# Attention steps in groups of four, expert weights read from f32, spare SBUF and bf16 copies, and a slot table by matmuls

## What was changed

Attention: the work of one Q or K chunk is spread over every group of four steps (matmuls 0 to 3, 3 to 6, 6 to 8, then the norm sums). Eleven chunks instead of eight are computed ahead of the attention. The order of the key tiles within a query tile changes (`JORD`). WQ and WK have two buffers and are read from f32; the maxima for the bias come from one table loaded once. The multiplication by the reciprocal moves from DVE to GpSimd.

Expert weights: W1 is read from f32 always. Pieces 0 to 2 of the next block land in a spare buffer SW and are moved to W1 by DVE for every block; piece 3 is loaded straight. Of W2, pieces 0, 1 and 3 of experts 1 to 7 come from bf16 copies (42 pieces of 1 MB, all issued during attention) and piece 2 from f32. The first expert's weights come from f32, during the output projection and behind it.

Output projection: four normalised tiles are kept instead of two, and transposed three steps behind. Slot table: one-hot matrices built on DVE and 32 matmuls replace the scatters. P1 results go to four 128-column slots in each of four banks (16 slots instead of 4).

```diff
-MUL_LAG = 29
 EW = 896
-NCAST = 128
-CAST_ATT = 72
-CAST_WO = 8
-CAST_BLK = 8
-
-
-def chunk_order(c):
-    if c == 0:
-        return [(m, tb) for tb in range(4) for m in (0, 1)]
-    return [(m, tb) for m in (0, 1) for tb in range(4)]
-
-
-CH_START = (0, 4, 8, 12, 16, 19, 22, 25)
-CH_SPLIT = ((0, 3, 6, 8),) * 4 + ((0, 4, 8, 8),) * 4
-CH_LAST = tuple(s0 + (2 if i < 4 else 1) for i, s0 in enumerate(CH_START))
+NCAST = 42
+CAST_NUM, CAST_DEN = 3, 2
+XPRE = 11
+
+
+def chunk_sequence():
+    seq = [(0, m, tb, -1, None) for tb in range(4) for m in (0, 1)]
+    seq += [(1, 1, tb, -1, None) for tb in range(3)]
+    for c in range(NPAIR - 1):
+        for i, (ahead, m, tb) in enumerate(((1, 0, 0), (1, 1, 3), (1, 0, 1), (2, 1, 0), (1, 0, 2),
+                                            (1, 0, 3), (2, 1, 1), (2, 1, 2))):
+            if c + ahead < NPAIR:
+                seq.append((c + ahead, m, tb, c, i))
+    return seq
+
+
+CHUNKS = chunk_sequence()
+EARLY = 11
+CHUNK_AT = {(at, i): n for n, (c, m, tb, at, i) in enumerate(CHUNKS) if i is not None}
+CHUNK_NO = {(c, m, tb): n for n, (c, m, tb, at, i) in enumerate(CHUNKS)}
+READY = [max(n for n, ch in enumerate(CHUNKS) if ch[0] == c) + 1 for c in range(NPAIR)]
+
+
+JORD = ((0, 3, 1, 4, 2, 5, 6, 7), (1, 0, 2, 5, 3, 6, 4, 7), (3, 0, 4, 1, 5, 2, 6, 7), (5, 0, 6, 1, 7, 2, 3, 4))
+
+
+def jof(g):
+    return JORD[(g % NSTEP) // 8][g % 8]
...
+    def p1_slot(n):
+        o = n % 4 * BLK
+        return p1_ps[n // 4 % 4][:, o:o + BLK]
+
+    def chunk_bank(n):
+        return PV if n < EARLY and n % 2 else PJ
...
-        for n in range(CAST_ATT):
-            cast_piece(n)
-        e.wait_ge(S.bo_in, 16)
-        for ts in range(NTS):
-            e.wait_ge(xr2_in[ts // 4], 64)
+            c, k, half = 1 + n // (2 * NCP), n // 2 % NCP, n % 2
+            src, dst = (c * NPC + COPIED[k]) * 128 + half * 64, ((c - 1) * NCP + k) * 128 + half * 64
+            e.dma_start(w2b_d[dst:dst + 64], w2_d[src:src + 64], max_dma_last_dim=2048).then_inc(S.w2c, 16)
...
+        NQ = NPAIR * 4
+        n = 0
+        for q in range(NQ):
+            c, qc = q // 4, q % 4
+            if q == 0:
+                load_wq(2)
+            if qc == 0 and c + 2 < NPAIR:
+                load_wk(c + 2)
+            if qc == 2 and c + 3 < NPAIR:
+                load_wq(c + 3)
+            if q == 4 * NPAIR - 4:
+                e.wait_ge(S.qk_mm, len(CHUNKS))
+                e.dma_start(WOT[:].rearrange("p (k o) -> p k o", k=NDC),
+                            woT_d.rearrange("(k p) o -> p k o", p=128)).then_inc(S.wot_in, 16)
+                for ts in range(4):
+                    e.dma_start(X[ts][:], x_d[ts * 128:(ts + 1) * 128]).then_inc(xr2_in[0], 16)
+            if q == 4 * NPAIR - 3:
+                e.wait_ge(S.pv_mm, 32 * (NPAIR - 1))
+                for ts in range(4, XPRE):
+                    e.dma_start(X[ts][:], x_d[ts * 128:(ts + 1) * 128]).then_inc(xr2_in[ts // 4], 16)
+                e.wait_ge(S.bo_in, 16)
+            while n < min(NCAST, (q + 1) * CAST_NUM // CAST_DEN):
+                cast_piece(n)
+                n += 1
+            if q > 4 * NPAIR - 2:
...
+        first_w1(0)
+        for ts in range(10, NTS):
+            add_bo(ts)
+        for i in range(1, NPC):
+            e.wait_ge(S.wo_mm, 5 * i)
+            first_w1(i)
...
+        e.wait_ge(S.l2_apply, NTS)
+        for i in range(NPC - 1):
+            e.wait_ge(x_out[i + 1], 64)
+            if i == 1:
+                e.wait_ge(x_out[3], 64)
+            first_w2(i)
...
+        def load_w1(b, i):
+            col = b * NPC + i
             e.indirect_dma_start(
-                out=dst[:, i * 8192:(i + 1) * 8192], out_offset=None, in_=src[0:512 * (far + 1)],
+                out=W1[:, i * 8192:(i + 1) * 8192], out_offset=None, in_=w1_d,
                 in_offset=bass.IndirectOffsetOnAxis(ap=widx[:, col:col + 1], axis=0),
-                bounds_check=last_row[far], oob_is_err=False).then_inc(landed[i], 16)
-
-        e.wait_ge(S.tab_in, 16)
-        e.wait_ge(xn_out[0], 8 * NTS)
-        e.wait_ge(xn_out[1], 8 * NTS)
-        e.wait_ge(S.xg_zero, 1)
+                bounds_check=last_row, oob_is_err=False).then_inc(S.w1p3, 16)
+
+        def load_w1_ahead(b, i):
+            col = b * NPC + i
+            e.indirect_dma_start(
+                out=SW[:, i * 8192:(i + 1) * 8192], out_offset=None, in_=w1_d,
+                in_offset=bass.IndirectOffsetOnAxis(ap=widx[:, col:col + 1], axis=0),
+                bounds_check=last_row, oob_is_err=False).then_inc(sw_in[i], 16)
+
+        def load_w2(b, i):
+            if i in COPIED:
+                col = b * NCP + COPIED.index(i)
+                e.indirect_dma_start(
+                    out=W2[:, i * 8192:(i + 1) * 8192], out_offset=None, in_=w2b_d,
+                    in_offset=bass.IndirectOffsetOnAxis(ap=widb[:, col:col + 1], axis=0),
+                    bounds_check=last_copied, oob_is_err=False).then_inc(w2p[i], 16)
+                return
+            col = b * NPC + i
+            e.indirect_dma_start(
+                out=W2[:, i * 8192:(i + 1) * 8192], out_offset=None, in_=w2_d,
+                in_offset=bass.IndirectOffsetOnAxis(ap=widx[:, col:col + 1], axis=0),
+                bounds_check=last_row, oob_is_err=False).then_inc(w2p[i], 16)
...
+                load_w2(b, 3)
+            if nxt:
+                for i in range(1, NSW):
                     if b:
-                        e.wait_ge(w1p[i], 16 * b)
-                    load_piece(W1, w1b_d, w1p, b + 1, i)
-                if i == 1:
-                    if b:
-                        e.wait_ge(y_out[(b - 1) % 2], 16 * ((b - 1) // 2 + 1))
+                        e.wait_ge(sw_mv[i], b)
                     else:
-                        e.wait_ge(S.x_out, 16 * NTS)
-                    gather_rows(b)
+                        e.wait_ge(S.sw_set, i + 1)
+                    load_w1_ahead(b + 1, i)
+            if b:
+                e.wait_ge(S.y_out, 16 * b)
+            else:
+                for r in range(4):
+                    e.wait_ge(x_out[r], 64)
+            gather_rows(b)
             if nxt:
-                for i in range(NPC):
+                e.wait_ge(S.p1_mm, 32 * (b + 1))
+                if b:
+                    e.wait_ge(S.w1p3, 16 * b)
+                load_w1(b + 1, 3)
+                if after:
+                    e.wait_ge(sw_mv[0], b + 1)
+                    load_w1_ahead(b + 2, 0)
+                for i in range(NPC - 1):
                     e.wait_ge(S.p2_piece, NPC * b + i + 1)
                     if b:
                         e.wait_ge(w2p[i], 16 * b)
-                    load_piece(W2, w2b_d, w2p, b + 1, i)
+                    load_w2(b + 1, i)
         scatter_rows(NB - 1)
...
+            if n is not None and s % 4 == 1:
+                project(n, 3, 6)
+            if n is not None and s % 4 == 2:
+                project(n, 6, NDC)
             if g >= LAG:
                 weighted_values(g - LAG)
-            if g < NG and c + 1 < NPAIR:
-                for i in range(8):
-                    if s == CH_LAST[i] + 1:
-                        norm_sums(c + 1, i)
-                if s == CH_LAST[7] + 3:
-                    spread_bound(c + 1)
-
-        e.wait_ge(S.wot_in, 16 * NDC)
+            if n is not None and s % 4 == 0:
+                project(n, 0, 3)
+            if n is not None and s % 4 == 3:
+                norm_sums(n)
...
-        for step in range(NTS + 2):
+        for step in range(NTS + 4):
...
+        for col in range(32):
+            if col % 8 == 0:
+                e.wait_ge(S.tab_op, 1 + 2 * (col // 8 + 1))
+            m = e.matmul(LG[:, 128:128 + 5 * NB], OHP[:, col * 128:(col + 1) * 128],
+                         OHV[:, col * 5 * NB:(col + 1) * 5 * NB], start=(col == 0), stop=(col == 31))
+        m.then_inc(S.tab_mm, 1)
...
+        def move_w1(b, i):
+            e.wait_ge(S.p1_mm, 32 * (b - 1) + 8 * (i + 1))
+            e.wait_ge(sw_in[i], 16 * b)
+            e.tensor_copy(W1[:, i * 8192:(i + 1) * 8192], SW[:, i * 8192:(i + 1) * 8192]).then_inc(sw_mv[i], 1)
```

More of the change, by code:

```diff
@@ L184, in build_program @@
     WOT = at("WOT", [128, NDC * 1024], BF16, 160 * KB)
-    X = [x_at(f"X{ts}", (176 + 4 * ts) * KB if ts < 4 else 4 * (ts - 4) * KB) for ts in range(NTS)]
-    XLN2 = at("XLN2", [128, 2 * 1024], BF16, 48 * KB)
+    X = [x_at(f"X{ts}", (176 + 4 * ts) * KB if ts < 4 else 4 * (ts - 4) * KB + (512 if ts >= XPRE else 0)) for ts in range(NTS)]
+    LN4 = at("LN4", [128, 4 * 1024], BF16, 48 * KB + 512)
+    XLN2 = at("XLN2", [128, 2 * 1024], BF16, 56 * KB + 512)
     HID = at("HID", [128, 32 * BLK], BF16, 128 * KB)
-    XR = at("XR", [128, 2 * 1024], F32, 144 * KB)
@@ new lines, in build_program @@
+    bsel = at("bsel", [24, 2 * 128], BF16, 192 * KB + 256)
+    LS = at("LS", [128, 128], F32, 168 * KB)
+    EX = at("EX", [128, 128], F32, 168 * KB + 512)
+    PR = at("PR", [128, 128], F32, 169 * KB)
```

(186 more changed lines are left out.)

554 lines of the change are left out of this document (259 added, 295 removed).

## The program it belongs to

```python
# per core: x is [2048, 1024], 16 heads of 64, 8 experts of 1024 -> 4096 -> 1024
h = layernorm(x)
Q, K, V = h @ Wq.T + bq, h @ Wk.T + bk, h @ Wv.T + bv
s = Q @ K.T / 8 + rel_bias[clip(i - j, -128, 128) + 128]    # per head
x = x + (softmax(s) @ V) @ Wo.T + bo
h = layernorm(x)
p, e = top_k(softmax(h @ gate_w.T), 2)
x = x + sum_k p[k] * (relu(h @ w1[e[k]] + b1[e[k]]) @ w2[e[k]] + b2[e[k]])
```

## Baseline

| | before |
|---|---|
| time, median of 3 runs (lowest to highest) | 3050.08 us (3044.36 to 3055.71) |
| profiled execution: its time, and the span of its slowest core | 3040.47 us, 3038.9 us |
| spans of the 8 cores | 2861.3 to 3038.9 us |
| PE, PEld, DVE, ACT, POOL busy | 65%, 38%, 23%, 35%, 19% of the span |
| DMA moved | 375.16 MB in 122,743 packets |
| chain that ended last | PE 43%, DMA 29%, issue 8%, unknown queue or another core 8% |

### Its profile

The page is one execution under the profiler, slowest core; times in us unless marked ns, Lnnn a source line. Parts: engine busy times, 40 slices in busy tenths (PEclk is TensorE's granted clock), DMA queues, the critical chain, the costliest instruction groups (busy, mean ns, idle before and its releaser), DMA issues.

```text
span 3038.9 us, 47186 instructions; the slowest of 8 cores (2861.3 to 3038.9 us)
## 1 busy us (share of the span) xinstructions
PE 1967.7 (65%) x16535; PEld 1157.0 (38%) x16535; DVE 687.8 (23%) x1414; ACT 1057.5 (35%) x1877; POOL 574.1 (19%) x626
## 2 busy tenths in 40 slices
PE   0186575475577753524444422698899989998998
PEld 0041121121122221213333321566666666666665
DVE  0264453454456641230000000001000000010000
ACT  0146475474567831211111110222332233333322
POOL 1000000000000130031111110323333333233331
PEclk9998787797899976757777666899999999999999
DMA  9999999999910259437988899361725171615100
GB/s 196 124 115 121 125 121 126 128 121 125 130 24 25 70 181 164 114 136 94 117 112 116 119 214 166 74 250 40 261 92 207 33 254 40 240 39 236 59 25 3
DMA packets 122743, 375.16 MB, mean 123 GB/s; under 512 B 52142, under 2 KB 52398, under 8 KB 114136
## 3 DMA queue, kind: packets, MB, share of 16 engines
q0 software_dynamic: 96720, 302.77, 55.6%
q1 hardware_dynamic: 25800, 69.38, 8.0%
HBM read 1010.99 MB, written 173.79 MB: 390 GB/s over the span
## 4 chain that ended last, share of the span: by engine, by line
PE 43%; DMA 29%; issue 8%; another core or an unknown queue 8%; DVE 5%; ACT 4%; SPq 1%; POOL 1%; DVEq 0%; ACTq 0%; POOLq 0%
PE p_ps L772 18%; PE p_ps L792 15%; DMA w2b<-w 11%; DMA ET<-rexp 5%; DMA DEN<-U 5%; DMA rd<-RCP 4%; PE PV L681 2%; ACT PH L1221 2%; PE VA L630 2%; PE wo_ps L713 2%; DMA xn<-lntm 2%; PE PJ L593 1%; DVE PH L964 1%; ACT HID L1257 1%
## 5 line engine op out<-in xcount | busy, mean ns | idle before, releaser
L772 PE MATMUL p_ps<-XT,W 128*128 128x128 bf16 x9984 | 645.1, 229 | 412.4 <-DMA W<-w1b,widx 275.6
L1257 ACT ACTIVATE HID<-p_ps,b1x 128x128 bf16<-128x128 f32 x1248 | 427.4, 368 | 1267.2 <-PE p_ps L772 1180.0
L772 PEld LDWEIGHTS p_ps<-XT,W 128*128 128x128 bf16 x9984 | 619.1, 103 | 440.7 <-issue 432.6
L1221 ACT ACTIVATE PH<-SR,BIAS 128x1024 bf16<-128x1024 f32 x512 | 532.2, 1114 | 328.1 <-PE SR L661 326.3
L792 PE MATMUL p_ps<-W,HID 128*128 128x512 bf16 x2496 | 549.8, 381 | 11.0 <-DMA W<-w2b,widx 11.0
L681 PE MATMUL PV<-PH,VT 128*65 128x512 bf16 x1024 | 287.0, 407 | 188.7 <-DVE U L994 184.6
L792 PEld LDWEIGHTS p_ps<-W,HID 128*128 128x128 bf16 x2496 | 241.7, 98 | 316.8 <-issue 34.2
L1172 DVE SCALAR_TENSOR_TENSOR XR<-p_ps,TAB,XR 128x512 f32<-128x512 f32 x78 | 55.0, 746 | 1182.3 <-PE p_ps L792 715.6
L681 PEld LDWEIGHTS PV<-PH,VT 128*65 128x65 bf16 x1024 | 110.8, 117 | 338.9 <-issue 263.9
L528 POOL DMA_INDIRECT W<-w1b,widx x152 | 152.9, 1006 | 333.8 <-PE p_ps L772 320.4
L528 POOL DMA_INDIRECT W<-w2b,widx x152 | 151.5, 997 | 299.7 <-PE p_ps L792 278.4
(11 more groups left out here) (162 smaller groups left out, 1148.0 us busy)
## 6 DMA issues: line engine op xcount, KB each, us to landing
w1b<-w POOLq DMA_DIRECT2D x64, 1024.0 KB, 18.8
w2b<-w POOLq DMA_DIRECT2D x64, 1024.0 KB, 19.2
XI<-x SPq DMA_DIRECT2D x16, 512.0 KB, 27.4
RB<-rd SPq DMA_DIRECT2D x64, 128.0 KB, 10.1
X<-x SPq DMA_DIRECT2D x16, 512.0 KB, 10.0
W<-w1b SPq DMA_DIRECT2D x4, 2048.0 KB, 30.9
out<-X SPq DMA_DIRECT2D x16, 512.0 KB, 17.0
W<-w2b SPq DMA_DIRECT2D x4, 2048.0 KB
```

What stands on the lines that cost most here:

```text
L772: m = e.matmul(p1_ps[n % 4][:, 0:BLK], W1[:, o:o + 128], XT[:, xo + dc * BLK:xo + (dc + 1) * BLK], start=(dc == 0), stop=(dc == NDC - 1))
L1221: e.activation(PH[h][:, po:po + 1024], SR[(2 * g + h) % 3][:], AF.Exp, bias=BIAS[:, bo:bo + 1], scale=1.0).then_inc(S.s_exp, 1)
L1257: e.activation(HID[:, fc * BLK:(fc + 1) * BLK], p1_ps[n % 4][:, 0:BLK], AF.Relu, bias=b1x[:, (b % 2) * 32 + fc:(b % 2) * 32 + fc + 1], sca ...
```

## A guess before measuring

No single engine but three stretches (front and attention, output projection, expert blocks) were taken to set the time: 3050 - 70 - 180 - 90 - 25 - 320 - 60 + 120 + 25 = 2450 us, range 2340 to 2600.

## On the chip

Faster: a run takes 24.6% less time than it did.

The kernel takes 2302.12 us (median of 4 runs, 2288.72 to 2309.29), against 3049.25 us before: a ratio of 0.7544, 95% interval 0.7502 to 0.7586. The spans of the 8 cores are 2249.0 to 2306.3 us. In some executions the cores of one die show a lower granted clock and take some per cent longer; times and ratios here leave those out.

A forecast was written before the change was run, and what follows sets the result against it.

The forecast's parts named there:

- The front: Start of the kernel, behind loads sharing the DMA engines with bf16 copies: issuing those only from attention on takes 70 us off.
- Attention: Attention stretch: fewer copies, tables loaded a pair earlier and projections spread evenly take 8 x 23 = 180 us off.
- about 95 us a pair: Attention: expected time of one head pair after the change, where a pair took 118 us.
- the 80 of the forecast: Attention: the prediction counted 42 bf16 copies in place of 80.
- The output projection: Output projection: four buffers remove waits such as 23.00 us for a store and overlap the normalisation; 90 us off.
- The slot table: Slot table: 56.05 us of issue for 32 table scatters turn into vector work and matmuls; 25 us off.
- the first W2: Expert blocks: loading the first W2 costs another 25 us.
- The first six blocks: Expert blocks: six took the first 522 us behind the copies, would need 202 at the later pace; 320 us off.
- The pace: Later expert blocks, 33.7 us each: deeper PSUM slots shorten PE's wait for HID, 1.5 us x 39 = 60 off.
- may save 1.5 us: Expert blocks: saving per block from deeper PSUM slots, out of 2.6 us of PE waiting for HID.
- The changes of expert: Expert blocks: five of eight pieces come from f32, so each change stalls PE; 7 x 17 = 120 us back.
- the stall of 15 to 20 us: Expert blocks: PE stall per change of expert, with a 2 MB piece taking 17 us at 125 GB/s.

## Afterwards

### Why the prediction was wrong

The main cause of the measured 25% is fewer bf16 copies of expert weights. They had filled the DMA engines, and the first expert blocks had waited behind them; they were cut from 128 to 42, and those spread thinly over attention. With all of these copies left out of the kernel before, its attention takes 704 instead of 857 us, its output projection 179 instead of 211, its front 13 us less, and its first six expert blocks pass in 254 instead of 538 us, with a stall of some 50 us for one change of expert among them. In the changed kernel these parts make, as an estimate, 13 + 153 + 32 + 337 us, of which the changes of expert, now mostly loaded from f32, take 182 back: 353 of the 733 us, or about half. (In the kernel before without copies the f32 loads had cost all that the blocks won, and the total fell only to 2851.1 from 3055.1 us.) With 30 copies put back into the attention of the changed kernel, it takes 2538.8 instead of 2302.1 us and its attention 838 instead of 622 us, nearly all that attention had won.

The other half is order and handover: deeper PSUM slots, later transposes in the projection, a new order of attention's steps, and a shorter front. The new order by itself is worth 704 - 639 = 65 us, both without copies, and only where traffic does not bind. The direction was foreseen, and that copies, normalisation and slots would matter; the time, 2450 us with a range of 2340 to 2600, was 148 us too high, because three terms were too small, and the reason given for the front was mostly wrong.

- **The front**, 70 us for copies of expert weights issued later: 69.7 us by the first exponential. The number is right, but mostly by luck: with those copies left out altogether the kernel before gained only 13 us here. On the slowest core V's first matmul started at 139.1 us before, at 127.2 without the expert copies and at 60.9 in the changed kernel. The change also drops the copies of WK, WQ and WO to bf16 (2 MB each, 69 to 105 us from issue to landing in the kernel before) and moves the load of b2, for which DVE waits ahead of the first layer norm, from behind the bias tables to the head of SyncE's queue. No run separates these two.
- **Attention**, 180 us. The step that failed is "about 95 us a pair": it came to 78.5 (628.3/8), 229 us in all. The 85 us that the last pairs took in the kernel before, with the DMA engines nearly idle, was taken as close to a floor, but that stretch still ran the old order, which without any expert copies needs 704/8 = 88 us a pair. The effect of the new order came on top, and 42 copies turned out to be free: 622 us with them, 639 without. They also replaced fewer copies than the 80 of the forecast: 59 were issued within attention on the slowest core.
- **The output projection**, 90 us. It came to 138. Of the two reasons named, four buffers against waits for a store and an overlap of the normalisation, the first was the smaller part. With the four buffers kept and only the lag of the transposes put back, the stretch rose from 75 to 170 us; without the copies but with two buffers and the old lag, the kernel before had 179 in place of 211. So of the 136 us (medians) the lag gave 95, the lighter traffic 32, and some 9 are left for the buffers and the rest. The step that failed is the size of the overlap: PE's program order had held the next tile's matmuls behind a layer norm, 10.6 us a tile instead of 4.7.
- **The slot table**, 25 us off, and 25 us back for the first W2. The stretch from the last projection matmul to the first P1 (a block's matmuls with W1) fell by 4.7 us. 50.3 us of it are left for routing and table (878.7 to 929.0 us), and then the gather of the first tokens takes 22.45 us in the queue where the first expert's W2 is being loaded. The price was paid by the gather instead of P2 (the matmuls with W2); the net of zero was close, in part by luck.
- **The first six blocks**, 320 us. From P2 of the first block to P2 of the seventh, the kernel before took 538.3 us (1403.4 to 1941.7), 337 more than six blocks at 33.5 us. Right within 17 us, and the cause too: without the copies the kernel before needs 254 us for them, one change of expert included.
- **The pace**, 60 us. The step that failed is that deeper PSUM slots "may save 1.5 us": blocks went from 33.5 to 29.8 us, 38 x 3.7 = 141 us. The forecast took the wait that the rows put down to HID (the result of the ReLU), 2.6 us a block, and discounted it without a reason. With 16 slots handed over by fours as the only change to the kernel before, a block took 30.15 us at an unchanged clock of 0.86: the whole wait went, and P1's matmuls took another 0.8 us less (15.5 instead of 16.3), so the handshake after every 8 matmuls had cost more than the rows of that wait.
- **The changes of expert**, 120 us back. They cost 26 us each instead of 17, 182 us in all. The step that failed is the stall of 15 to 20 us. The price of a piece was too high (17 us taken from the copies at 125 GB/s; loads into SBUF ran at 168 to 182 GB/s, 12 us a piece), yet the stall came out larger. By an estimate from 16.8 MB at the 225 GB/s measured in one change, a change keeps the DMA engines full for some 75 us, and blocks of 30 us leave less time to hide that than blocks of 33.5. The faster pace takes back part of its own gain, as the slots alone showed: 107 us of pace, 63 won. With W1 loaded straight instead of through the spare SBUF the expert phase took 53 us more, and with all of W2 read from f32 a change cost 44 us, 18 more than with three bf16 pieces.

The sum of the misses: attention 49, projection 48, pace 81, first blocks 17 and slot table with the first W2 5 too low; against them, the changes cost 62 more than forecast, and the stretch between attention and projection grew by 10 us. That is 128 us net, of the 133 by which the spans (732.6 us saved) passed the forecast of 600.

What stays open: the share of single parts within the 65 us of the new order (even groups of four, three more chunks computed ahead, double WQ and WK, the order of key tiles, the bias table loaded once, the multiplication on GpSimd) was not separated, nor the share of the granted clock in them (0.92 in the old order without copies, 0.97 in the new one). The four buffers of the projection had no run of their own, and in the front some 57 us have no single cause shown.

### What to carry to other kernels

That no engine waits for background copies does not make them free: transfers in a round trip on the critical path stretched from 3.0 to 14.3 us (median of the RB transfers) once the DMA engines were full. 42 copies cost this attention nothing, 30 more cost 7.2 us each on average; where between the two the cost sets in was not measured. When an engine's program order is the pipeline, look for the instruction that waits for another engine's chain and move it some steps back; here that gave 95 us of the output projection, 82 of the whole, for three changed lags. Take a forecast that hits in one term as unproven until its cause was tested: the front came out to the microsecond for a reason that carried a fifth of it. And price a faster pace together with the transfers that were hidden behind the slower one.

### What the runs showed of the hardware

- With the copies at full DMA share the core moved 108 to 125 GB/s, counted in bytes as the profile counts them; f32 to bf16 loads into SBUF 168 to 182 GB/s; in a change with three bf16 pieces among eight it moved 225 GB/s.
- The changed kernel's attention was not faster without its 42 copies (639 against 622 us), though the median RB transfer fell from 5.1 to 3.0 us.
- One group of 16 projection matmuls mostly took 3.49 us in the pipelined order and 4.34 to 5.95 us where PE waited ahead of each tile. The granted clock of the whole run rose from 0.86 to 0.95 as PE's busy share rose from 65% to 82%.
